# Order of ScalarE's first loads, and the number of warm-up products, in a four-layer conditional residual kernel

## What was changed

ScalarE issues x of batch 0 first and the ids second. x of batch 1 is issued after w2 of batch 0 (the token layer's weights) and ahead of b1 and v. The number of warm-up products goes from six to five.

```diff
-WARMUP = 6
+WARMUP = 5
...
+            load_x(0)
             act.dma_start(ids_sb[:, :], ids).then_inc(ids_in, 16)
-            load_x(0)
-            load_x(1)
             act.wait_ge(ids_in, 16)
             first = act.value_load(ids_sb[0:1, 2 * BATCHES:2 * BATCHES + 1], min_val=0, max_val=w2.shape[0] - 1)
             load_w2(0, first)
+            load_x(1)
             act.dma_start(b1_sb[:, :], b1.to_broadcast([P, ATT])).then_inc(b1_in, 16)
             act.dma_start(v_sb[:, :], v.to_broadcast([P, ATT])).then_inc(v_in, 16)
```

## What the kernel has to compute

```python
x = x + (x @ W0[id0] + b0[id0])                       # layer 0, 64 categories
# layer 1, over tokens: mask by id1 (prefix, postfix or all but itself)
s = tanh(x @ W1 + b1) @ v
p = softmax(where(mask, s, -1e30)); x = x + (p @ x) / count(mask)
x = x + (x @ W2[id2].T + b2[id2])                     # layer 2, 8 subjects
z = relu(x @ Wd[id3] + bd[id3])                       # layer 3, 8 profiles
y = x + z @ Wu[id3] + bu[id3]
x = x + layernorm(y) * g[id3] + b[id3]
```

## Baseline

| | before |
|---|---|
| median of 3 runs | 90.1 us (89.54 to 90.27) |
| profiled execution | 90.17 us |
| its span | 88.5 us |
| granted TensorE clock, mean | 0.983 |
| PE, DVE, ACT, POOL busy | 83%, 61%, 50%, 55% |
| PE busy from 7.5 to 13.4 us | 5.78 us of 5.90 |
| PE busy from 20 to 40 us | 19.67 us of 20.00 |
| DMA share from 0 to 7.5 us, 7.5 to 13.4 us, 20 to 40 us | 0.59, 0.98, 0.85 |

### One profiled run, no edit

One profiled execution on the slowest core, in us unless ns is written; L12 is line 12 of the kernel. 1 busy time (PEld: TensorE's weight loads), 2 busy tenths in 40 slices (PEclk: granted clock), 3 DMA queues, 4 the chain that ended last, 5 costly groups with the idle time before them and its releaser, 6 DMA issues.

```text
span 88.5 us, 1581 instructions
## 1 busy us (share of the span) xinstructions
PE 73.3 (83%) x364; PEld 55.9 (63%) x364; DVE 53.9 (61%) x262; ACT 44.7 (50%) x136; POOL 48.7 (55%) x103
## 2 busy tenths in 40 slices
PE   3996999898999999999999999969985658655400
PEld 3765877586869878896888888637833544632300
DVE  0100333969397698679778967966693695190380
ACT  0005103346816764982878297378819937248000
POOL 6424264322100674997496199439627944967940
PEclk9999999999999999999999999999999999999985
DMA  0797999975977999960003002000300120030123
GB/s 0 245 255 214 365 402 384 318 258 137 285 239 262 389 398 399 385 228 18 0 0 119 7 0 101 18 4 0 119 0 0 50 73 3 0 119 0 40 79 119
DMA packets 7386, 13.34 MB, mean 151 GB/s; under 512 B 1090, under 2 KB 1346, under 8 KB 7378
## 3 DMA queue, kind: packets, MB, share of 16 engines
q1 hardware_dynamic: 6208, 11.38, 36.4%
q10 hardware_dynamic: 1170, 1.86, 6.5%
HBM read 11.13 MB, written 2.11 MB: 150 GB/s over the span
## 4 chain that ended last, share of the span: by engine, by line
PE 55%; DVE 18%; ACT 7%; DMA 5%; issue 4%; POOL 4%; SPq 2%; POOLq 1%; DVEq 0%
PE ps_v L308 15%; PE ps_l L297 12%; PE ps_y L372 7%; DMA w_sb<-w_dram 5%; DVE x_fm L469 5%; PE ps_sd L355 5%; PE ps_p L345 5%; PE ps_y L364 4%; DVE stats L480 4%; ACT n_tm L605 3%; PE ps_y L297 2%; SPq L238 2%; PE ps_sd L317 2%; POOL x3c L706 2%; PE ps_t L334 1%
## 5 line engine op out<-in xcount | busy, mean ns | idle before, releaser
L308 PE MATMUL ps_v<-wt_sb,x_fm 128*128 128x320 f32 x64 | 20.0, 437 | 0.3 <-ACT v_tm L565 0.3
L715 POOL TENSOR_TENSOR scaled<-n_tm,gc_sb 128x256 f32<-128x256 f32 x14 | 9.9, 726 | 10.8 <-ACT n_tm L605 10.8
L706 POOL TENSOR_TENSOR x3c<-x_tm,gc_sb 128x256 f32<-128x256 f32 x16 | 11.3, 725 | 6.4 <-DMA gc_sb<-table_dram 6.4
L297 PE MATMUL ps_l<-x_fm,w_sb 128*128 128x256 f32 x56 | 13.3, 380 | 0.7 <-DMA w_sb<-w_dram 0.7
L308 PEld LDWEIGHTS ps_v<-wt_sb,x_fm 128*128 128x128 f32 x64 | 11.1, 190 | 3.6 <-issue 0.9
L297 PEld LDWEIGHTS ps_l<-x_fm,w_sb 128*128 128x128 f32 x56 | 10.6, 190 | 3.0 <-issue 1.4
L413 DVE SCALAR_TENSOR_TENSOR x_fm<-ps_l,w_sb,x_fm 128x256 f32<-128x256 f32 x14 | 6.1, 479 | 9.2 <-PE ps_l L297 9.2
L480 DVE BATCH_NORM_STATS2 stats<-ps_y 128x6 f32<-128x256 f32 x16 | 6.1, 424 | 8.7 <-PE ps_y L372 8.7
L561 ACT ACTIVATE ps_v<-pre 128x128 f32<-128x128 f32 x8 | 2.2, 281 | 17.5 <-DVE pre L418 17.5
L355 PE MATMUL ps_sd<-x_fm,wt_sb 128*128 128x257 f32 x32 | 9.1, 407 | 2.0 <-DVE x_fm L469 2.0
L372 PE MATMUL ps_y<-wt_sb,z_fm 128*128 128x256 f32 x32 | 8.4, 385 | 2.3 <-ACT x_tm L600 2.3
(11 more groups left out here) (64 smaller groups left out, 118.1 us busy)
## 6 DMA issues: line engine op xcount, KB each, us to landing
wt_sb<-w_dram SPq DMA_DIRECT2D x8, 257.5 KB, 6.8
w_sb<-w_dram SPq DMA_DIRECT2D x8, 257.0 KB, 5.1
gc_sb<-table_dram SPq DMA_DIRECT2D x8, 256.0 KB, 8.7
out_dram<-out_tm SPq DMA_DIRECT2D x7, 256.0 KB, 2.0
wt_sb<-w_dram SPq DMA_DIRECT2D x5, 321.0 KB, 4.6
x_fm<-xT_dram SPq DMA_DIRECT2D x5, 256.0 KB, 4.8
wt_sb<-w_dram ACTq DMA_DIRECT2D x3, 321.0 KB, 4.9
x_fm<-xT_dram ACTq DMA_DIRECT2D x3, 256.0 KB, 2.9
```

Source lines behind the costliest of these rows:

```text
L297: mm = nc.tensor.matmul(l0_bank[b][:, m * SEQ:(m + 1) * SEQ], w0_sb[b][:, k * DIM + m * P:k * DIM + (m + 1) * P], x0_fm[b][:, k, :], start ...
L308: mm = nc.tensor.matmul(ps_v[:, s * 512:s * 512 + V_COLS], x1_fm[b][:, k, s * P:(s + 1) * P], wt_sb[b][:, k * V_COLS:(k + 1) * V_COLS], st ...
L706: nc.gpsimd.tensor_tensor(x3c[b][:, s, :], x3_tm[b][:, s, :], gc_sb[b][:, DIM:2 * DIM], ALU.add).then_inc(x3c_ready, 1)
L715: nc.gpsimd.tensor_tensor(scaled[b][:, s, :], n_tm[b][:, s, :], gc_sb[b][:, 0:DIM], ALU.mult).then_inc(scaled_ready, 1)
```

## Forecast, written ahead of the run

The prediction took w0 of batch 0's transfer to hold the kernel at its start. Of 0.7 us gross gain, ScalarE's later queue left about 0.3 us: 90.1 - 0.3 = 89.8 us, range 89.1 to 90.6 us.

## On the chip

New time over old: 1.025, so slower.

The changed kernel took 92.24 us (median of 6 runs, 92.06 to 93.59), and the ratio of its time to the kernel before is 1.025 (95% interval 1.020 to 1.030): slower. Its profiled execution took 92.19 us with a span of 90.5 us, 2.0 us above the span of before.

The account below looks back on a forecast made before the run.

Parts of the forecast that it names:

- The kernel is held at its start by w0 of batch 0, and an earlier first product could be carried to the end: Start of TensorE: first product at 7.62 us waits 0.7 us for w0; PE later busy 19.67 of 20 us.
- w0 lands 0.5 to 0.8 us earlier: First layer's load: with 256 KB of x of batch 1 out of its way, w0 lands at about 6.8 us.
- Five warm-up products do not stand in the way: TensorE's warm-up: five products of 0.92 us each end at about 6.0 us, before w0 lands.
- The ids go out 0.5 us later, so w2 goes to 3.6 us and v to 4.9 us: ScalarE's queue: one issue of 0.51 us delays w2 from 3.13 us; x of batch 1 adds 0.45 us before v.
- The token products start between 10.5 and 11.4 us, which leaves 0.3 us of gain: L308: v lands between 9.5 and 10.4 us, x1 takes 0.88 us; about 0.3 of 0.7 us is left.
- The sum was closed there: Final sum, taken at the token products' start: 90.1 us less 0.3 us of remaining gain gives 89.8 us.
- The other side: x of batch 1 lands near 10 us, 90.7 us: Second L297 group: x of batch 1, issued near 4.0 us behind w2, makes it wait; no separate chance given.

## Afterwards

### Why the prediction was wrong

**The main cause.** The prediction was 89.8 us, in a range of 89.1 to 90.6 us; the changed kernel took 92.24 us. The change issues the ids behind the 256 KB of x of batch 0, and they landed at 3.27 us, after 2.05 us in flight. ScalarE waits for the ids before it issues anything more, so its first load behind that wait, w2 of batch 0, went from 3.13 to 4.17 us. With the issue of x of batch 1 behind it, v went from 3.99 to 5.54 us, and x of batch 2 from 5.98 to 7.54 us. By then SyncE's x and w0 of batch 3 were already out, and x of batch 2 landed at 15.2 us instead of 12.0 us. Layer 0 of batch 2 started at 15.27 us instead of 13.39 us, and the span grew from 88.5 to 90.5 us. With x of batch 2 issued earlier the changed kernel took 91.44 us instead of 92.24 us; with VectorE's wait for v put behind x1 as well it came to 1.0037 (0.9989 to 1.0085) of the kernel before. Against the kernel before, the time with the ids alone moved was 1.0099 (1.0046 to 1.0153), with x of batch 1 alone moved, the ids first, 1.0032 (0.9989 to 1.0074), and with both moves and five warm-up products 1.025: the two moves share one slack, the 1.41 us by which x of batch 2 used to land ahead of its product.

**The kernel is held at its start by w0 of batch 0, and an earlier first product could be carried to the end.** Half right. w0 did end the first wait (7.49 us). But the next transfers had little slack behind it: in the kernel with only x of batch 1 moved, the first product started at 6.20 us, 1.42 us earlier, and layer 0 of batch 1 still at 9.31 us against 9.44 us, since w0 of batch 1 had just landed. That PE was busy in 19.67 of 20 us later on said nothing of what the first 15 us could absorb.

**w0 lands 0.5 to 0.8 us earlier.** Right in direction, too small: it landed about 1.9 us earlier (5.6 us). Taking x of batch 1 out of its way is not the only thing that does this: with the ids alone moved, and x of batch 1 still ahead, w0 flew 3.0 us instead of 4.86 us. It didn't matter, since nothing of it was left at layer 0 of batch 1.

**Five warm-up products do not stand in the way.** Borne out by the trace: they ended at 5.33 us and w0 came 0.39 us later. A run of this part alone was not made. In the changed kernel TensorE waited 1.89 us ahead of layer 0 of batch 1, so that a sixth product, under 1 us, could not have set its start; the granted clock was 1.00 in this stretch in both kernels.

**The ids go out 0.5 us later, so w2 goes to 3.6 us and v to 4.9 us.** Mis-sized: only the later issue was counted, and a longer flight was put at nothing without a reason. The issue moved by 0.42 us, as forecast, but the flight grew too, to 2.05 us behind x of batch 0, against 1.19 us in the kernel with the ids first and x of batch 1 moved. Reading the ids and issuing w2 took another 0.9 us, so w2 went to 4.17 us. In the kernel before, ScalarE was still issuing x of batch 1 until 2.19 us and read the ids right behind it, so their flight cost it nothing. v went to 5.54 us, its flight hardly changed (5.5 to 5.6 us), and it landed at 11.2 us, outside the 9.5 to 10.4 us of the prediction.

**The token products start between 10.5 and 11.4 us, which leaves 0.3 us of gain.** Wrong, as v was late: VectorE's x1 of batch 0, which waits for v, started at 11.23 us, and the token products at 12.25 us.

**The sum was closed there.** This is the step that failed, together with the mis-sized ids. The prediction followed the queue of ScalarE to v and stopped, and took the start of the token products for the lag of the whole kernel; x of batch 2 was put at nothing. It was issued 1.56 us later too, flew 7.7 us instead of 6.0 us, landed 3.26 us later, and set the end. With SyncE's loads of x and w0 of batch 3 put behind it, it flew 6.4 us and the changed kernel took 91.40 and 91.12 us. Taking the wait for v away from the changed kernel gained nothing (92.28 and 92.44 us), so x of batch 2 alone suffices for the whole loss. Taking away only the wait for x of batch 2 left 91.44 us, so a right size for v would already have put the forecast outside its range, but not at 92.24 us.

**The other side: x of batch 1 lands near 10 us, 90.7 us.** The landing was well judged (about 9.6 us, TensorE waited 1.89 us), the price was not: layer 0 of batch 1 started at 9.58 us against 9.44 us before, a loss of only 0.14 us, while the 2 us came from the loads behind it.

### What to carry to other kernels

A tiny load whose value gates an engine's further issues belonged ahead of the big ones here: its delay is paid by all that this engine issues afterwards, not by its own reader alone. When a queue's order is changed, follow every later transfer of that queue to the product that needs it, take the slack of each (need less landing), and see which transfers of other queues overtake it; stop only where slack is left. A gain at the first product counts only as far as the second and third products' own transfers are early too.

### What the runs showed of the hardware that was not expected

A load issued 1.56 us later landed 3.26 us later, as its flight grew from 6.0 to 7.7 us; with 513 KB of another engine's loads put behind it, the flight fell to 6.4 us. Being issued first was not always enough: in the kernel with x of batch 1 alone moved, the same load flew 7.2 us although it went out 0.16 us ahead of the other engine's. Why stays open.

The 0.1 KB of ids behind a 256 KB load took 2.05 us to land in the changed kernel, against 1.19 us ahead of it, and ScalarE's first issue that depends on them came at 4.17 to 4.34 us in every kernel with this order, against 2.89 and 3.13 us with the ids first.

w0 of batch 0 took 4.86 us in flight in the kernel before, and 2.6 to 3.0 us in every kernel in which either of the two moves was made. Both moves take traffic away from it, in different ways; which bytes these were is not settled.
